# Mixture weights computed in three parts by batches, first part masked straight from PSUM, and x's first step loaded on ScalarE's queue

## The edit

The mixture weights are computed in three parts by batches: 0 to 15 (step 0), 16 to 79, and 80 to 127. Part 0 is multiplied by the mask straight from PSUM on VectorE, into `mixbd`; parts 1 and 2 are copied to `mix_all`, part 2 late in the last stage of the start-up. The second half of x's first step is loaded on ScalarE's queue, and the load of step 1's x comes after those of B. The bias transpose, the transposes of gw1 and gw2 and those of the main weights come later, and orders on ScalarE and VectorE follow that.

```diff
--- before.py
+++ after.py
@@ -203,6 +203,7 @@
         s_mps, s_msa, s_msd = sem("mix_ps"), sem("mix_copied_act"), sem("mix_copied_dve")
+        s_mp0 = sem("first_mix_ps")
         s_mbps, s_mbsb = sem("mixbias_ps"), sem("mixbias_sb")
@@ -263,8 +264,15 @@
         ps_m = [ps_c, ps_g, ps_d[0], ps_d[1]]
-        MG = C // 4
         MO = C // 4
+        MIXED = [(0, NT * BT), (NT * BT, NB // 2 + NT * BT), (NB // 2 + NT * BT, NB)]
+
+        def mix_part(j, n0, n1):
+            return ps_m[j][:, 0:MO * (n1 - n0)].rearrange("p (o b) -> p o b", o=MO)
+
+        def mix_home(j, n0, n1):
+            return mix_all[:, MO * j:MO * (j + 1), n0:n1]
+
         RS0 = 2 * P
@@ -323,12 +331,11 @@
                   .then_inc(s_ld["mixw"], 16)
-            sp.dma_start(xs[0][:, NT // 2:NT, :], x_v[0][:, NT // 2:NT, :]).then_inc(s_x[0], 16)
             sp.dma_start(mbn, row(mixb, 1, BT)).then_inc(s_ld["mixb"], 16)
-            sp.dma_start(xs[1][:, :, :], x_v[1]).then_inc(s_x[1], 16)
             for e in range(E0):
...
                              ffb[e].rearrange("(c p) r -> p c r", p=P)).then_inc(s_ld["bn"], 16)
+            sp.dma_start(xs[1][:, :, :], x_v[1]).then_inc(s_x[1], 16)
             sp.dma_start(wn, wmain.rearrange("(c p) h -> p c h", p=P)).then_inc(s_ld["w"], 16)
@@ -445,12 +452,18 @@
                 wait(pool, s_vp, u)
+                if isinstance(u, int) and u == 1:
+                    pool.wait_ge(s_msa, 4)
+                elif isinstance(u, int) and u == 2:
+                    pool.wait_ge(s_msa, 6)
+                    pool.wait_ge(s_msd, 2)
                 pool.tensor_tensor(
...
                     row(row(repmask[:, :], 1, NT), 3, C), ALU.mult).then_inc(s_bd, 1)
-                if isinstance(u, int) and u == 0:
-                    pool.wait_ge(s_ss["rs"], 1)
+                bias_mixed(u)
+
+            def bias_mixed(u):
                 wait(pool, s_v, u)
@@ -467,10 +480,9 @@
             pool.wait_ge(s_const, 4)
-            pool.wait_ge(s_msa, MG // 2)
-            pool.wait_ge(s_msd, MG // 2)
             pool.wait_ge(s_mbsb, 1)
-            mixing(0)
+            pool.wait_ge(s_ss["rs"], 1)
+            bias_mixed(0)
             for d, src in ((gammaT, gamma), (betaT, beta)):
@@ -539,8 +551,9 @@
             act.dma_start(b2b, b2.partition_broadcast(P)).then_inc(s_ld["b2"], 16)
+            act.dma_start(fsb, fside.partition_broadcast(P)).then_inc(s_ld["side"], 16)
             act.dma_start(xs[0][:, 0:NT // 2, :], x_v[0][:, 0:NT // 2, :]).then_inc(s_xf, 16)
-            act.dma_start(fsb, fside.partition_broadcast(P)).then_inc(s_ld["side"], 16)
+            act.dma_start(xs[0][:, NT // 2:NT, :], x_v[0][:, NT // 2:NT, :]).then_inc(s_x[0], 16)
@@ -570,17 +583,21 @@
             x_transposed(0)
+            u_out(0)
             act.wait_ge(s_sp["bias"], 1)
-            nc.scalar.activation(biasT[:, :], ps_g[:, 0:NB], ACT.Copy).then_inc(s_ss["bias"], 1)
-            for g in range(0, MG, 2):
-                act.wait_ge(s_mps, g // 4 + 1)
-                o = MO * (g % 4) + 4 * (g // 4)
-                nc.scalar.activation(mix_all[:, o:o + 4, :].rearrange("p o b -> p (o b)"),
-                                     ps_m[g % 4][:, :], ACT.Copy).then_inc(s_msa, 1)
-            u_out(0)
-            x_transposed(1, (0, 1))
+            nc.scalar.activation(biasT[:, :], ps_t[:, 0:NB], ACT.Copy).then_inc(s_ss["bias"], 1)
+
+            def mix_copied(part, j):
+                act.wait_ge(s_mps, part)
+                n0, n1 = MIXED[part]
+                nc.scalar.activation(mix_home(j, n0, n1), mix_part(j, n0, n1), ACT.Copy).then_inc(s_msa, 1)
+
+            mix_copied(1, 0)
+            mix_copied(1, 1)
             gate0_exp(0)
-            x_transposed(1, (2, 3))
+            mix_copied(1, 2)
+            mix_copied(1, 3)
+            x_transposed(1)
             act.wait_ge(s_ld["norm"], 16 * 2 * NT)
@@ -659,17 +676,19 @@
+                    gm_out(0)
+                    u_out(1)
+                    x1_reorder(0, 0)
                     w_hi(0)
                     w_hi(1)
-                    gm_out(0)
-                    x1_reorder(0, 0)
-                    u_out(1)
+                    x1_reorder(0, 2)
+                    x_transposed(2, (0, 1))
                     w_hi(2)
                     w_hi(3)
-                    x_transposed(2, (0, 1))
-                    x1_reorder(0, 2)
+                    x_transposed(2, (2, 3))
+                    mix_copied(2, 0)
+                    mix_copied(2, 2)
                     gate0_exp(1)
-                    x_transposed(2, (2, 3))
@@ -807,29 +826,25 @@
             dve.wait_ge(s_sp["pm"], 1)
-            V.tensor_copy(pm[:, :, :].rearrange("p c u -> p (c u)"), ps_c[:, 0:HC * UC]).then_inc(s_ss["pm"], 1)
-
-            for g in range(1, MG, 2):
-                dve.wait_ge(s_mps, g // 4 + 1)
-                o = MO * (g % 4) + 4 * (g // 4)
-                V.tensor_copy(mix_all[:, o:o + 4, :].rearrange("p o b -> p (o b)"),
-                              ps_m[g % 4][:, :]).then_inc(s_msd, 1)
+            V.tensor_copy(pm[:, :, :].rearrange("p c u -> p (c u)"), ps_t[:, 0:HC * UC]).then_inc(s_ss["pm"], 1)
+
+            dve.wait_ge(s_mp0, 1)
+            dve.wait_ge(s_const, 4)
+            for j in range(4):
+                last = V.tensor_tensor(
+                    mixbd[:, :, :, MO * j:MO * (j + 1)],
+                    mix_part(j, *MIXED[0]).rearrange("p o (t r) -> p t r o", r=BT),
+                    row(row(repmask[:, :], 1, NT), 3, MO), ALU.mult)
+            last.then_inc(s_bd, 1)
             dve.wait_ge(s_mbps, 1)
...
             V.tensor_copy(rs[:, :], ps_v[:, RS0:RS0 + UC]).then_inc(s_ss["rs"], 1)
-
             dve.wait_ge(s_sp["b"], 1)
...
             V.tensor_tensor(b_lo[:, :], ps_t[:, :], b_hi[:, :].bitcast(fp32), ALU.subtract).then_inc(s_ss["b"], 1)
-            dve.wait_ge(s_sp["gw1"], 1)
-            dve.wait_ge(s_zero, 2)
-            for t in range(NT):
-                V.tensor_copy(gw2bd[G1 * t:G1 * t + G1, t, :], ps_g[G1 * t:G1 * t + G1, Q * G1:Q * G1 + E1])
-            V.tensor_copy(ga[:, :, 0:G1], ps_g[:, 0:Q * G1].rearrange("p (q g) -> p q g", q=Q))\
-             .then_inc(s_ss["gw1"], 1)
             gates0(0)
@@ -929,10 +944,17 @@
+                    for t in range(NT):
+                        x1_out(0, t, xs[0])
                     w_lo(0)
                     w_lo(1)
+                    dve.wait_ge(s_sp["gw1"], 1)
+                    dve.wait_ge(s_zero, 2)
                     for t in range(NT):
-                        x1_out(0, t, xs[0])
+                        V.tensor_copy(gw2bd[G1 * t:G1 * t + G1, t, :],
+                                      ps_v[G1 * t:G1 * t + G1, Q * G1:Q * G1 + E1])
+                    V.tensor_copy(ga[:, :, 0:G1], ps_v[:, 0:Q * G1].rearrange("p (q g) -> p q g", q=Q))\
+                     .then_inc(s_ss["gw1"], 1)
                     dve.wait_ge(s_ld["conv"], 16 * Q)
@@ -941,6 +963,9 @@
                     w_lo(3)
+                    for j in (1, 3):
+                        dve.wait_ge(s_mps, 2)
+                        V.tensor_copy(mix_home(j, *MIXED[2]), mix_part(j, *MIXED[2])).then_inc(s_msd, 1)
                     gates0(1)
@@ -1130,79 +1155,73 @@
             for c in range(HC):
-                last = T.transpose(ps_c[:, c * UC:(c + 1) * UC], aw[:, c * P:(c + 1) * P], ident[0:UC, 0:UC])
+                last = T.transpose(ps_t[:, c * UC:(c + 1) * UC], aw[:, c * P:(c + 1) * P], ident[0:UC, 0:UC])
             last.then_inc(s_sp["pm"], 1)
-            pe.wait_ge(s_ss["ctx"], 1)
-            T.transpose(ps_g[:, 0:NB], bex, idp).then_inc(s_sp["bias"], 1)
             pe.wait_ge(s_x[0], 16)
-            for t in (2, 3):
-                pe.wait_ge(s_xt, t - 1)
-                t1(0, xs[0], t)
+            pe.wait_ge(s_xt, 1)
+            t1(0, xs[0], 2)
+
+            def mixture(part):
+
+                n0, n1 = MIXED[part]
+                for o in range(MO):
+                    for j in range(4):
+                        last = T.matmul(ps_m[j][:, o * (n1 - n0):(o + 1) * (n1 - n0)],
+                                        wkr[C * j:C * (j + 1), o, :, :].rearrange("k r i -> k (r i)"),
+                                        attT[C * j:C * (j + 1), n0:n1], start=True, stop=True)
+                return last
...
             pe.wait_ge(s_ss["wkr"], 1)
+            pe.wait_ge(s_ss["ctx"], 1)
+            mixture(0).then_inc(s_mp0, 1)
+            pe.wait_ge(s_xt, 2)
+            t1(0, xs[0], 3)
+            pe.wait_ge(s_ld["mixb"], 16)
+            T.matmul(ps_v[:, P:P + NB], mbn.rearrange("k r o -> k (r o)"), attT[0:K0], start=True, stop=True)
             pe.wait_ge(s_ss["pm"], 1)
-            pe.wait_ge(s_ss["bias"], 1)
-
-            for half in range(2):
-                for j in range(4):
-                    if half and j % 2 == 0:
-                        pe.wait_ge(s_msa, j // 2 + 1)
-                    elif half:
```

(78 more changed lines are left out.)

## What the kernel has to compute

```python
# x: (128, 32, 512) float32, cond: (128, 128)
# layer 0, conditioning: a small network gives mixture weights att over K = 8 kernels
h = gelu(cond @ W0 + b0); h = gelu(h @ W1 + b1)
att = softmax(h @ W2 + b2)                       # (128, 8)
agg_w = einsum('bk,koi->boi', att, weight)       # (128, 32, 32): the mixture weights
agg_b = att @ bias_k
f = einsum('boi,bih->boh', agg_w, x) + agg_b[:, :, None]
# layer 0, ffn: 4 experts of rank 16, the top 2 chosen by softmax gates (router Wr)
x = x + sum_e gates[e] * ((f @ A[e].T) @ B[e].T) * 4
# layer 1, conditioning: grouped convolution over h (9 taps, 4 groups) + context bias
c = conv(x, convw) + (cond @ ctxw.T)[:, :, None] + fside[None, :, None]
# layer 1, ffn: c @ Wmain.T + experts of rank 16 (8, top 2, router with a layer norm)
x = x + main(c) + lora(c)
```

## Where the time went without the edit

| what | value |
|---|---|
| time, median of 3 runs | 328.54 us |
| profiled execution, own time | 320.46 us |
| profiled execution, span | 318.7 us |
| PE busy | 291.0 us (91%) |
| DVE busy | 198.7 us (62%) |
| ACT busy | 125.0 us (39%) |
| POOL busy | 97.6 us (31%) |
| mean granted TensorE clock | 0.984 |

### Profiler output for the unedited kernel

The page is one execution under the profiler, slowest core; times in us unless marked ns, Lnnn a source line. Parts: engine busy times, 40 slices in busy tenths (PEclk is TensorE's granted clock), DMA queues, the critical chain, the costliest instruction groups (busy, mean ns, idle before and its releaser), DMA issues.

```text
span 318.7 us, 6083 instructions
## 1 busy us (share of the span) xinstructions
PE 291.0 (91%) x1957; PEld 237.5 (75%) x1957; DVE 198.7 (62%) x503; ACT 125.0 (39%) x261; POOL 97.6 (31%) x127
## 2 busy tenths in 40 slices
PE   4897899699999999999999998999999899898995
PEld 3797757577887788778867886788777677686883
DVE  1368864712749474947494749474957455858885
ACT  4424734313822382238223822382237225103240
POOL 5363224114221322132113221322113226214751
PEclk9999999969999999999999999999999999989999
DMA  5963697895299429942994298429544970002887
GB/s 136 290 91 132 164 247 182 220 243 131 99 279 179 105 99 284 177 100 102 262 191 107 101 285 168 102 99 248 113 98 170 218 139 2 0 0 98 334 334 292
DMA packets 74023, 52.75 MB, mean 165 GB/s; under 512 B 44156, under 2 KB 61004, under 8 KB 74000
## 3 DMA queue, kind: packets, MB, share of 16 engines
q1 hardware_dynamic: 72752, 51.75, 64.1%
q10 hardware_dynamic: 848, 0.55, 0.7%
q0 software_dynamic: 400, 0.16, 0.3%
HBM read 35.67 MB, written 16.78 MB: 165 GB/s over the span
## 4 chain that ended last, share of the span: by engine, by line
PE 61%; DMA 16%; DVE 10%; ACT 5%; issue 4%; SPq 3%; DVEq 0%; ACTq 0%
DMA xg<-x1d 13%; PE ps_d L1091 10%; PE ps_g L1091 9%; PE ps_a L1052 8%; PE ps_c L1213 8%; PE ps_a L1041 4%; PE ps_t L1229 3%; PE ps_d L1254 2%; ACT xq L601 2%; DMA x1d<-xq 2%; PE ps_d L1255 2%; ACT xT L551 1%; DMA y_all<-in_L_cond_W_dram 1%; PE ps_t L1091 1%; PE ps_d L1420 1%
## 5 line engine op out<-in xcount | busy, mean ns | idle before, releaser
L487 POOL TENSOR_TENSOR o1l<-o,o1h 128x512 fp32r<-128x512 f32 x30 | 39.3, 1311 | 160.8 <-ACT o L613 160.8
L1091 PE MATMUL ps_d<-wt_hi,o1h 128*128 128x336 f32 (+1 forms) x120 | 42.0, 350 | 0.3 <-DVE y_all L927 0.3
L1213 PE MATMUL ps_c<-xg,cw 96*32 96x512 f32 x256 | 35.0, 619 | 6.9 <-DMA xg<-x1d 6.9
L1091 PE MATMUL ps_d<-wt_hi,o1l 128*128 128x336 f32 (+1 forms) x120 | 39.5, 329 | 0.0
L1091 PE MATMUL ps_d<-wt_lo,o1h 128*128 128x336 f32 (+1 forms) x120 | 39.5, 329 | 0.0
L921 DVE TENSOR_TENSOR oT<-ps_c,biasT 128x512 f32<-128x512 f32 x32 | 21.9, 685 | 26.0 <-PE ps_c L1213 26.0
L601 ACT ACTIVATE xq<-y_all 128x512 f32 (+1 forms) x29 | 32.4, 1144 | 11.8 <-DVE y_all L927 7.3
L1091 PE MATMUL ps_g<-wt_hi,o1h 128*128 128x336 f32 x112 | 35.5, 317 | 0.3 <-ACT tmp_all L628 0.2
L1091 PE MATMUL ps_g<-wt_hi,o1l 128*128 128x336 f32 x112 | 35.5, 317 | 0.0
L1091 PE MATMUL ps_g<-wt_lo,o1h 128*128 128x336 f32 x112 | 35.3, 316 | 0.0
L927 DVE TENSOR_TENSOR y_all<-ps_d,xs 128x512 f32 (+1 forms) x28 | 18.4, 688 | 21.4 <-PE ps_d L1255 21.4
(11 more groups left out here) (240 smaller groups left out, 586.9 us busy)
## 6 DMA issues: line engine op xcount, KB each, us to landing
xg<-x1d SPq DMA_DIRECT2D x64, 254.0 KB, 4.6
xg<-x1d SPq DMA_DIRECT2D x32, 256.0 KB, 3.7
x1d<-xq SPq DMA_DIRECT2D x30, 256.0 KB, 2.1
xs<-in_x_dram SPq DMA_DIRECT2D x6, 1024.0 KB, 9.2
out_dram<-xT SPq DMA_DIRECT2D x16, 256.0 KB, 2.1
out_dram<-xg SPq DMA_DIRECT2D x16, 256.0 KB, 2.4
y_all<-in_L_ffn_weight_dram SPq DMA_DIRECT2D x1, 1024.0 KB, 6.9
tmp_all<-in_x_dram SPq DMA_DIRECT2D x1, 1024.0 KB, 5.5
```

The lines of the kernel that those rows point to most:

```text
L487: pool.tensor_tensor(lo, o1[t % 2][:, :, :], hi.bitcast(fp32), ALU.subtract).then_inc(s_o1l, 1)
L1091: last = T.matmul(bank[:, 0:columns], a[:, Q - 1 - q, :], w[:, q, first:first + columns], start=(q == 0 and n == 0), stop=(q == Q - 1 and ...
L1213: last = T.matmul(ps_c[C * g:C * g + C, :], cw[0:KC, g, :, :].rearrange("p q o -> p (q o)"), xg[0:KC, t % 2, :, g, :], start=True, stop=True)
```

## Timing with the edit

Run time went up by 5.1%.

The kernel became slower: 341.16 us, the median of 10 runs (336.98 to 344.86), against 328.86 us for the kernel before (10 runs, 322.62 to 335.83). The ratio is 1.051, with a 95% interval of 1.042 to 1.060; it leaves out slow executions, of which the kernel before had more, and so lies above the ratio of the medians. The profiled execution took 341.95 us with a span of 340.2 us, 21.5 more than the span of before; the kernel before varied by 13 us over these ten executions, and its profiled one (320.46 us) was quicker than all of them.

What follows compares the result with a forecast made beforehand. The prediction took one start-up chain, from mixture products through step 0's gate chain to step 1's on DVE, as the bound. Its terms, -2.7 + 0.5 + 4.8 - 1.0 = +1.6 us, turned 328.54 into 330.0 us, range 326.3 to 333.0.

Steps and rivals of the forecast that it cites:

- One part of the mixture: Start-up, mixture products: one part of 32 products on 16 columns takes 1.2 to 1.8 us, estimated from a half's 1.17 us.
- It starts about 2 us earlier: Start-up: the mixture products, at 12.92 us before, start about 2 us earlier without biasT and two transposes ahead of them.
- v of step 0: Start of step 0's gate chain: near 19.9 us instead of 22.67, minus 2.7 us.
- The ScalarE work: ScalarE in the start-up: bias and four copies of part 1 beside step 1's xT copies give back about 0.5 us.
- added work on VectorE: Behind x1 of step 0, ahead of step 1's gate chain: copies, w_lo and a wait for mixture part 2 add 4.6 to 5.0 us.
- the 1 us that was to go out of the chain: Step 1's gate chain to TensorE's transposes, 6.35 us before: perhaps 1 us of that goes.
- the part that I laid to GpSimd: Step 1's gate chain: part of its 6.35 us was said to be held up by GpSimd; no separate size given.
- The whole sum, +1.6 us: Start-up up to step 1's gate chain and transposes: -2.7 + 0.5 + 4.8 - 1.0 = +1.6 us, the rest untouched.
- The slower case I named: Start-up loads: a mixw load delayed by x could cost 2 us more; no chance given for this case alone.

## Review

### Why the prediction was wrong

It forecast 330.0 us, in a range of 326.3 to 333.0, and gave 0.06 to a loss of over 2%. The kernel took 341.16 us against 328.86, a ratio of 1.051, so a loss of 5.1% (4.2 to 6.0). **The cause of the loss is TensorE's clock in the start-up.** In the changed kernel's trace it ran at 1.2 GHz from the first product to 47.9 us and again from 58.2 to 71.9 us; in the kernel before it reached 2.4 GHz near 11.5 us and ran low only from 62.8 to 69.6. With nine full-size products added in idle time before x's transposes, and nothing else, the changed kernel took 328.46 us, 12.7 less. Between the profiled executions they took 19.8 us off the span (340.2 to 320.4), of the 21.5 that lay between the kernel before and the changed one.

Below, a round is four mixture instructions, one in each PSUM bank, and counts of u (x times A and Wr) and of mix(0) (the mixing of the result for step 0) are instructions in the trace, two for each product. "At equal clock" compares the changed kernel and the kernel before, each with the nine products added.

- **One part of the mixture (part 0, the first of the three, 32 products of 16 columns in 16 rounds) takes 1.2 to 1.8 us: failed, and this is the step that broke the forecast.** I scaled a half's 1.17 us (8 rounds at 0.11 us), a row at 2.4 GHz, to work that would run at 1.2 GHz. Part 0 took 3.6 us, at 0.21 us a round; at 2.4 GHz, behind the nine products, its rounds took 0.11 us. The same factor then hit every product to 47 us, which the sum had at nothing: 16 u instructions took 3.62 us instead of 1.90, the eight of mix(0) 1.94 instead of 1.08. I took all durations from rows at one level and never asked whether the new order would still reach that level.
- **It starts about 2 us earlier: failed.** Part 0 started at 12.83 us; the halves had started at 12.92. The text takes the third and the fourth tile's transposes of x away from before it, but the third's still stand there (from 11.79, 1.11 us). x's first transposes came 1.45 us later (8.80 against 7.35), and the mixture matrices, whose copy started at 11.61 instead of 9.08, 2.5 us later. On ScalarE's queue the side row stands ahead of x's first half now and the second half behind it; with all the loads put back the transposes started at 7.75 us, and which of the moves counts was not parted.
- **v of step 0, the start of its gate chain, 2.7 us earlier: failed as measured, nearly right at equal clock.** It started at 30.37 us, 7.7 later. At equal clock it was 2.2 us earlier (22.53 against 24.74).
- **The ScalarE work gives back 0.5 us: too small.** At equal clock the transposes of step 0's gates start at 30.87 against 31.03 us, so all but 0.2 of the 2.2 us had gone by then. TensorE stood 1.75 us for ScalarE's copies of step 1's x on the way there, where it stood 0.25 before.
- **4.6 to 5.0 us of added work on VectorE ahead of step 1's gate chain, less 1: about right.** At equal clock the chain starts 4.7 us later and TensorE's transposes behind it 4.1 us later, and VectorE stood 2.21 us waiting for mixture part 2, where I had put 1.2. Of the 1 us that was to go out of the chain, 0.6 went: from its start to the transposes it took 5.7 us against 6.35. It did not come from the part that I laid to GpSimd, for which no row was shown: one VectorE instruction of the chain still took 1.54 us, as one took 1.48 before. The whole sum, +1.6 us, was meant for the delay at these transposes, and that was 4.1. That the spans at equal clock differ by 1.4 us is near the sum by luck: the rest was made up behind them. None of this is what the 12 us are.
- **The slower case I named** (the mixture matrices delayed by x, 2 us more) had the right event, 2.5 us late, but it does not carry the loss: with the loads put back the kernel still took 342.36 us.

What keeps the clock low is shown only in part. The loads put back alone (342.36 us), part 0 over 64 columns alone (341.97) and the fourth tile's transposes ahead of part 0 alone (337.36) each left the pace low to 46 us or later. With loads and order both put back, the clock rose at 12.5 us and fell at 16 us, soon behind part 0's 16-column products, and the time stayed at 338.78. With part 0 over 128 columns on top it took 331.65, 7.1 us less. The last 2.3% against the kernel before in that run are, from its trace, a second low stretch from 30 to 40 us and the later gate chain of step 1; I did not part them.

Two traces forbid a simpler account. Thin products don't bring the clock down by themselves: behind the nine added products part 0, with its 16 columns, ran at 0.11 us a round and the clock stayed up. And the order of before does not raise the clock each time: with 32 thin products added behind x's transposes the kernel before ran those same transposes in 1.97 us without a rise, stayed low to about 37 us and took 337.26 us in that execution. That the kernel before raised its clock with x's sixteen transposes and held it with mixture products eight times as wide, and that the change took both away, is therefore an argument from one profiled execution of each kernel and from the 7.1 us; it is not shown. Thin products added to the kernel before gave 334.40 against 329.00 with ranges that overlap, so what they cost it stays open too.

The Trainium skill, in "TensorE: Matmul & The Clock Gate", section "What's actually happening", says that for the array's clock "the default state is throttled, and activity releases the throttle". The trace agrees on the start: x's first eight transposes took 1.95 us before and 1.97 us after, against 1.04 for the same eight once the clock was up. By that section I would have expected the changed kernel's TensorE to be released; from 12 to 47 us this trace shows it nearly always busy (9.31 of 10 us from 20 us on, 10.00 of 10 from 40 us on) and at the low pace up to the end of that stretch, and here the measurement decides.

### What to carry to other kernels

Before you scale a duration from a trace, find out at which level of TensorE's clock it was taken and whether the new order will still be at that level there: compare one shape's duration in two places, as 16 u instructions (eight 68-column products) at 1.90 and 3.62 us here. Profile more than one execution where the clock may go either way: the same transposes raised it in one and not in another. Narrower products need not be shorter (at the low level 16 and 64 columns both took 0.21 us for a round of four instructions), and look for what they cost in the clock of all that stands behind them too: 16 columns instead of 128 cost 7.1 us in one order of the work, and with nine full-size products ahead of x's transposes they did not bring the clock down. Where a start-up waits for DMA, a few dense products nobody reads are cheap to try: nine of them were worth 12.7 us here between the medians and 19.8 between the profiled executions, and they tell at once whether a loss is the clock's.

### What the runs showed of the hardware that was not expected

- The record of the granted clock can be wrong from the start of a trace up to its first change to another level. In these traces the record reads 1.00 there while the products run at half pace: the changed kernel ran 16 u instructions in 3.52 us beside a recorded 1.00, and the same kernel with its loads and the order of x's transposes put back ran the same 16 in 3.52 us beside a recorded 0.50.
- TensorE stayed at 1.2 GHz for 36 us of nearly unbroken work, mixture rounds, 68-column u products and transposes in short groups, and went to 2.4 GHz just behind four products of 512 columns (45.42 to 47.47 us). That is no rule: with 32 thin products added to the kernel before, it rose near 37 us within sixteen transposes in a row (3.71 us). With the changed kernel's kinds of work it held 2.4 GHz from 11 to 69 us once nine dense products had come first.
- It can fall while TensorE is busy. In the changed kernel the clock fell at 58.2 us within 32 u instructions that ran without a gap (6.10 us, where 3.79 is full pace), and in the kernel with loads and order put back it fell at 16 us with TensorE busy for 4.00 of 4.00 us on both sides.
